# Order of the sums, row length of the stores and partitions of a small load in an eight-core layer kernel

## The chip, the cores and the metric
The kernel runs on all 8 cores of one Trainium2 chip. Every core does the same work on its own eighth of the 8192 tokens (1024 tokens), with no exchange between cores. The metric is the device time of the slowest core in microseconds; lower is better.

## The reference
The input x has shape (2, 4096, 2048), float32. Two steps, each followed by a layer norm:

```
y = ((x @ W_b_rank @ W_b_state) butterfly A_factors) @ W_c_rank @ W_c_model + D_vec * x
x = layernorm(x + y)
wq = clip(round(w / s), -1, 1) * s,  s = mean(|w|) + 1e-8      for w = W_up, W_gate, W_down
x = layernorm(x + (silu(x @ wq_up.T) * (x @ wq_gate.T)) @ wq_down.T)
```

W_up and W_gate are 8192 x 2048, W_down is 2048 x 8192, all float32. Ternary quantisation needs the mean of |w| over the whole matrix before the first element can be quantised.

## The kernel before
Each weight matrix is stored as 64 chunks of 128 x 2048 float32 (1 MB). Chunks are numbered 0 to 63 for up, 64 to 127 for gate, 128 to 191 for down. Each matrix is read twice: once for the sum of |w|, once to be quantised.

**First stage.** SyncE (SP) loads the 64 chunks of w_up into eight slots in turn (`slot[0]` to `slot[7]`), mixed with the eight tiles of u (`slot[8 + t]`, 128 tokens x 2048). ScalarE and VectorE share the sums of |w_up| (`w_sum`, split by `on_vector`). At the same time the small matrices of the first step are folded on TensorE (`wcm_s`, `h_s`, `g2t_s` hold operands), and for each tile t: TensorE transposes it (L337), ScalarE copies the transposes to `ufm`, TensorE multiplies (L348, L361), GpSimd scales by D_vec + 1 (L259), VectorE adds and takes the statistics, and the normalised tile is transposed into `s_fm`. The unnormalised tile stays in `slot[8 + t]` as residual. The sums order the chunks so that chunks 0 to 7 are still in `slot[0]` to `slot[7]` at the end.

**Up and gate.** TensorE does 32 matmuls of 128x512 for each of chunks 0 to 127 (L397), alternating over four PSUM tensors. VectorE quantises each chunk in two passes (L646, L649): chunks 0 to 7 from the slots, the rest from three buffers `stq` that SP loads on its queue; chunk n waits until chunk n - 3 is multiplied, since there are three `tern` buffers. ScalarE applies the silu to each up chunk (L514), which frees the PSUM tensor for chunk n + 4. Between the silus it sums |w_gate| and then |w_down| (`chunk_sum(j)`, L495), j = 0 to 127, from two buffers `sts` that it loads itself on its own queue; a buffer's next load is issued right after its sum. The loop over n does one silu and then one sum, and two sums where n is in `twice`. Sum 63 is needed by VectorE after it quantised chunk 61 (L682), sum 127 after chunk 125. Ahead of chunk 62 TensorE waits for silu 60 and makes the total (L368).

**The residual.** GpSimd stores `slot[8 + t]` to memory (`s_scr`), four DMAs per tile (L268), once chunk 3t + 2 is multiplied. The silu of chunk 32 + 4t overwrites that slot and waits for the store. SP loads the residual back in four blocks of 512 columns, z0 to z3, at chunks 133, 140, 150 and 181, in the same queue as the loads for VectorE.

**Down and end.** Chunks 128 to 191 are multiplied (L406) in four blocks of 16. VectorE adds each finished block to its residual block (L655), which ScalarE has normalised (L523). The last block goes tile by tile: VectorE takes the statistics, ScalarE and VectorE write the parts of `ost[t]` (L531, L701), SP stores each tile in two halves (L229).

The order of each engine is written out by hand; only semaphores tie the engines together.

Of the kernel before, what the change touches and what calls it, by code (L numbers as in the profile page):

```python
# [7 lines left out]
F32, BF16 = mybir.dt.float32, mybir.dt.bfloat16  # L8
# [5 lines left out]
TT = 8  # L14
D = 2048
# [8 lines left out]
def build_core():  # L24
    nc = bass.Bass("TRN2", target_bir_lowering=False, dynamic_dma_scratch_size=8192)
# [2 lines left out]
    wb_in = nc.dram_tensor("w_b_rank", [128, DC * 64], F32, kind="ExternalInput").ap()  # L28
    ax_in = nc.dram_tensor("a_x_sel", [16, 512], F32, kind="ExternalInput").ap()
    wcb_in = nc.dram_tensor("w_c_rank_b_state", [128, 256], F32, kind="ExternalInput").ap()  # L30
    wcm_in = nc.dram_tensor("w_c_model", [64, D], F32, kind="ExternalInput").ap()
    dvec_in = nc.dram_tensor("d_vec", [1, D], F32, kind="ExternalInput").ap()
    wu_in = nc.dram_tensor("w_up", [EC, 128, CH], F32, kind="ExternalInput").ap()
    wg_in = nc.dram_tensor("w_gate", [EC, 128, CH], F32, kind="ExternalInput").ap()
    wd_in = nc.dram_tensor("w_down", [EC, 128, CH], F32, kind="ExternalInput").ap()
    ident_in = nc.dram_tensor("ident", [128, 128], F32, kind="ExternalInput").ap()
    out = nc.dram_tensor("out", [T, D], F32, kind="ExternalOutput").ap()
    s_scr = nc.dram_tensor("s_scr", [4, 128, TT, 512], F32)

    es = ExitStack()  # L40
    EN = es.enter_context
# [72 lines left out]
    with ExitStack() as s:  # L114
        axsel_s = s.enter_context(nc.sbuf_tensor("axsel_s", [16, 512], F32))
        dv_s = s.enter_context(nc.sbuf_tensor("dv_s", [1, D], F32))
        a01_s = s.enter_context(nc.sbuf_tensor("a01_s", [16, 32], F32))
        a23_s = s.enter_context(nc.sbuf_tensor("a23_s", [16, 32], F32))
        hi_s = s.enter_context(nc.sbuf_tensor("hi_s", [16, 256], F32))
        lo_s = s.enter_context(nc.sbuf_tensor("lo_s", [16, 256], F32))  # L120
        lox_s = s.enter_context(nc.sbuf_tensor("lox_s", [128, 256], F32))
        m_s = s.enter_context(nc.sbuf_tensor("m_s", [128, 512], F32))
        wcb_s = s.enter_context(nc.sbuf_tensor("wcb_s", [128, 256], F32))
        wcm_s = s.enter_context(nc.sbuf_tensor("wcm_s", [64, D], F32))
        h_s = s.enter_context(nc.sbuf_tensor("h_s", [128, 128], F32))
        g2t_s = s.enter_context(nc.sbuf_tensor("g2t_s", [64, 64], F32))
    with ExitStack() as s:
        z0 = s.enter_context(nc.sbuf_tensor("z0", [128, TT * 512], F32))
        z1 = s.enter_context(nc.sbuf_tensor("z1", [128, TT * 512], F32))
# [44 lines left out]
        return i + RES if i < EC - RES else i - (EC - RES)  # L174

    def on_vector(i):
        return i % 6 in (2, 4) if i < 6 * TT else i % 2 == 0

    vec = [i for i in range(EC - 2) if on_vector(i)]
    sca = [i for i in range(EC - 2) if not on_vector(i)]  # L180
# [8 lines left out]
    with nc.Block() as block:  # L189

        @block.sync
        def _(e):
            def load_u(t):
                e.dma_start(out=slot[8 + t][:], in_=u_in[128 * t:128 * (t + 1), :]).then_inc(d_u[t], 16)

            for i in range(EC):
                if i == 1:
                    load_u(0)
                if i % 6 == 0 and 0 < i < 6 * TT:
                    load_u(i // 6)  # L200
                if i >= 8:
                    sum_waits(e, i - 8)
                if i < EC - 1:
                    e.dma_start(out=slot[i % 8][:], in_=wu_in[sum_chunk(i)]).then_inc(d_w[i % 8], 16)
            for q in range(4):
                e.dma_start(out=slot[7][:, 512 * q:512 * (q + 1)],
                            in_=wu_in[7][:, 512 * q:512 * (q + 1)]).then_inc(d_l[q], 16)
            for n in range(RES, 3 * EC):
                if n == RES:
                    e.wait_ge(t_y, 4 * TT)  # L210
                    e.wait_ge(t_sT, 2 * TT)
                    e.wait_ge(t_r, TT)
                if n >= RES + 3:
                    e.wait_ge(v_q, v_q_of(n - 3))
                e.dma_start(out=stq[n % 3][:], in_=chunk_src(n)).then_inc(d_q[n % 3], 16)

                if n == 133:
                    e.wait_ge(*mm_done(127))
                    e.dma_start(out=z0[:], in_=s_scr[0].rearrange("p t x -> p (t x)")).then_inc(d_z[0], 16)
                if n == 140:  # L220
                    e.dma_start(out=z1[:], in_=s_scr[1].rearrange("p t x -> p (t x)")).then_inc(d_z[1], 16)
                if n == 150:
                    e.wait_ge(a_st, 2 * EC)
                    e.dma_start(out=z2[:], in_=s_scr[2].rearrange("p t x -> p (t x)")).then_inc(d_z[2], 16)
                if n == 181:
                    e.wait_ge(*mm_done(177))
                    e.dma_start(out=z3[:], in_=s_scr[3].rearrange("p t x -> p (t x)")).then_inc(d_z[3], 16)
            def store(t, half):
                e.dma_start(out=out[128 * t:128 * (t + 1), 1024 * half:1024 * (half + 1)],  # L229
                            in_=ost[t][:, 1024 * half:1024 * (half + 1)]).then_inc(d_out, 16)  # L230

            for t in range(TT):
                if t < TT - 2:
                    e.wait_ge(a_o, 3 * (t + 1))
                    store(t, 1)
                    e.wait_ge(v_o, t + 1)
                    store(t, 0)
                else:
                    u = t - (TT - 2)
                    e.wait_ge(v_o, TT - 2 + 2 * (u + 1))  # L240
                    store(t, 0)
                    e.wait_ge(a_o, 3 * (TT - 2) + 2 * (u + 1))
                    store(t, 1)
            e.wait_ge(d_out, 2 * 16 * TT)


        @block.gpsimd
        def _(e):
            e.memset(ones[:], 1.0).then_inc(p_ones, 1)
            e.wait_ge(d_ident, 16)  # L250
            e.tensor_copy(out=identb[:], in_=ident[:]).then_inc(p_idb, 1)
            e.wait_ge(d_wb, 16)
            e.tensor_copy(out=wbq[:], in_=wbf[:]).then_inc(p_wbq, 1)
            for t in range(TT):
                for q in range(4):
                    if t == 0:
                        e.wait_ge(v_dv, q + 1)
                    e.wait_ge(t_ut, 4 * t + q + 1)
                    e.tensor_tensor(out=slot[8 + t][:, 512 * q:512 * (q + 1)],  # L259
                                    in0=slot[8 + t][:, 512 * q:512 * (q + 1)],  # L260
                                    in1=dvb[:, 512 * q:512 * (q + 1)], op=ALU.mult).then_inc(p_z, 1)

            e.wait_ge(v_h, 3)
            for t in range(TT):
                e.wait_ge(v_z, 4 * (t + 1))
                e.wait_ge(*mm_done(3 * t + 2))
                for n in range(4):
                    e.dma_start(out=s_scr[n, :, t, :],  # L268
                                in_=slot[8 + t][:, 512 * n:512 * (n + 1)]).then_inc(d_st[t], 16)


        @block.tensor
        def _(e):
# [20 lines left out]
            for half in range(2):  # L294
                for ch in range(2):
# [4 lines left out]
            dv_row(2)  # L300
            dv_row(3)
            e.wait_ge(v_fold, 7)
            e.matmul(ps_y[0][0:64, 0:64], h_s[:, 0:64], wbsT_s[:, 0:64], start=True, stop=False)
            e.matmul(ps_y[0][0:64, 0:64], h_s[:, 64:128], wbsT_s[:, 64:128],
                     start=False, stop=True).then_inc(t_fold, 1)
            e.wait_ge(d_wcm, 16)
            for k in range(4):
                e.wait_ge(v_fold, 8 if k < 2 else 7 + k)
                e.matmul((ps_f, ps_f2)[k % 2][0:64, 0:512], g2t_s[:], wcm_s[:, 512 * k:512 * (k + 1)],  # L309
                         start=True, stop=True).then_inc(t_fold, 1)  # L310
            e.wait_ge(d_ident, 16)

# [121 lines left out]
        def _(e):  # L434
# [20 lines left out]
                           [:, 8 * half:8 * (half + 1), 128 * t:128 * (t + 1)],  # L455
                           in_=ps_s[half][:].rearrange("p (c x) -> p c x", x=128)).then_inc(a_sT, 1)

            w_sum(0)
            w_sum(1)
            for t in range(TT):  # L460
                for q in range(4):
                    k = 4 * t + q
# [4 lines left out]
                if t:  # L467
                    s_copies(t - 1)
                    w_sum(6 * t)
                    w_sum(6 * t + 1)  # L470
                w_sum(6 * t + 3)
                e.wait_ge(v_ve, t + 1)
                e.activation(out=sqv[:, t:t + 1], in_=sqv[:, t:t + 1], func=AF.Sqrt).then_inc(a_sq, 1)
                w_sum(6 * t + 5)
# [62 lines left out]
        def _(e):  # L537
# [47 lines left out]
            for t in range(TT):  # L585
# [11 lines left out]
                for n in range(4):  # L597
# [182 lines left out]
```

## Time and profile before

| | |
|---|---|
| median of 3 runs | 1596.72 us (1596.49 to 1599.15) |
| profiled execution | 1597.27 us |
| its span on the slowest core | 1595.7 us |
| spans of the 8 cores | 1587.6 to 1595.7 us |
| PE busy | 1416.8 us (89%) |
| DVE busy | 949.7 us (60%) |
| ACT busy | 484.4 us (30%) |
| POOL busy | 62.7 us (4%) |
| DMA | 430.22 MB, mean 270 GB/s |

PE is TensorE, PEld its weight loads, DVE VectorE, ACT ScalarE, POOL GpSimd; a name with q (SPq, ACTq) is the engine's issue of a DMA. Busy time is the time in which an engine had an instruction in work. The span runs from the first to the last instruction of a core; the time of the run is a little longer. All times in the trace count from the start of the span. The granted clock is a share of 2.4 GHz.

### The profile page before, as it was taken

What the parts mean: (1) busy time and instruction counts of PE and PEld (TensorE: products, weight loads), DVE (VectorE), ACT (ScalarE), POOL (GpSimd) and SP (SyncE); (2) the same over time, 40 slices, a digit from 0 to 9 for tenths busy, and PEclk for the clock granted to TensorE, in tenths of its full rate; (3) what the DMA queues carried; (4) which work ended last, traced back from release to release, by engine and by line L of the source; (5) the groups of instructions that cost most, each with busy time, mean ns of one, the idle gap of its engine ahead of it and who ended that gap; (6) DMA issues with size and microseconds to landing.
All of it is one profiled execution on the core that took longest, in us unless ns stands there. A gap on an engine that the chain in (4) does not pass through costs nothing.

```text
span 1595.7 us, 17224 instructions; the slowest of 8 cores (1587.6 to 1595.7 us)
## 1 busy us (share of the span) xinstructions
PE 1416.8 (89%) x6600; PEld 656.3 (41%) x6600; DVE 949.7 (60%) x726; ACT 484.4 (30%) x525; POOL 62.7 (4%) x71
## 2 busy tenths in 40 slices
PE   7333209999989999999999999999999999999997
PEld 3222104444434444444444444444444444444443
DVE  2854536554454555456676667766655655755675
ACT  2656433443344555543333333300011010000104
POOL 1222100111000000000000000000000000000000
PEclk9666559999999999999999999999999999999999
DMA  9999996899999999999999999944445544444546
GB/s 289 338 339 337 342 333 214 271 313 314 317 333 307 331 329 331 331 317 338 337 338 337 336 336 333 334 168 158 171 172 211 189 169 145 157 158 155 196 151 211
DMA packets 61794, 430.22 MB, mean 270 GB/s; under 512 B 7105, under 2 KB 7361, under 8 KB 12113
## 3 DMA queue, kind: packets, MB, share of 16 engines
q1 hardware_dynamic: 40176, 285.23, 52.9%
q10 hardware_dynamic: 18978, 135.51, 25.8%
q0 software_dynamic: 2560, 8.39, 1.4%
q8 instruction: 53, 0.87, 0.2%
q14 instruction: 27, 0.22, 0.1%
HBM read 412.33 MB, written 16.78 MB: 269 GB/s over the span
## 4 chain that ended last, share of the span: by engine, by line
PE 63%; DMA 28%; ACT 4%; DVE 2%; issue 1%; SPq 0%; ACTq 0%; DVEq 0%
PE ps L397 33%; PE ps L406 27%; DMA sts<-w_gate 19%; DMA slot<-w_up 4%; ACT sts L495 4%; DMA slot<-u 3%; PE ps_u L337 1%; DMA dv_s<-d_vec 1%; DVE bnst L599 1%; DVE acc_u L582 1%; PE ps_u L279 0%; PE ps_f L309 0%; DMA sts<-w_down 0%; DVE slot L595 0%; PE ps_r L348 0%
## 5 line engine op out<-in xcount | busy, mean ns | idle before, releaser
L397 PE MATMUL ps<-s_fm,tern 128*128 128x512 bf16 x4096 | 891.4, 381 | 11.1 <-ACT hid L514 9.2
L397 PEld LDWEIGHTS ps<-s_fm,tern 128*128 128x128 bf16 x4096 | 401.7, 98 | 499.6 <-issue 22.0
L646 DVE TENSOR_SCALAR tern<-stq,hc 128x2048 bf16<-128x2048 f32 x180 | 231.5, 1286 | 463.8 <-PE ps L397 252.1
L649 DVE SCALAR_TENSOR_TENSOR tern<-stq,hc,tern 128x2048 bf16<-128x2048 f32 x180 | 423.3, 2352 | 19.5 <-DVE tern L646 0.9
L406 PE MATMUL ps<-tern,hid 128*128 128x512 bf16 x1920 | 414.7, 379 | 0.0
L495 ACT ACTIVATE sts<-sts 128x2048 f32<-128x2048 f32 x128 | 244.5, 1910 | 397.2 <-DMA sts<-w_down 229.3
L406 PEld LDWEIGHTS ps<-tern,hid 128*128 128x128 bf16 x1920 | 187.8, 98 | 226.8 <-issue 0.5
L523 ACT ACTIVATE z<-z,nmr,rstd 128x512 f32<-128x512 f32 x32 | 23.0, 800 | 440.2 <-DMA z<-s_scr 440.2
L337 PE MATMUL ps_u<-ident_s,slot 128*128 128x128 f32 x128 | 30.5, 418 | 75.4 <-DMA slot<-u 70.5
L514 ACT ACTIVATE hid<-ps,hc 128x1024 bf16<-128x1024 f32 x64 | 71.3, 1113 | 66.9 <-PE ps L397 42.4
L448 ACT ACTIVATE slot<-slot 128x2048 f32<-128x2048 f32 x36 | 68.6, 1911 | 50.1 <-DMA slot<-w_up 50.1
L687 DVE SCALAR_TENSOR_TENSOR hid<-ps,hc,hid 128x1024 bf16<-128x1024 f32 x64 | 81.8, 1278 | 0.0
L582 DVE TENSOR_REDUCE acc_u<-slot 128x1 f32<-128x2048 f32 x23 | 52.5, 2282 | 27.1 <-DMA slot<-w_up 27.1
L337 PEld LDWEIGHTS ps_u<-ident_s,slot 128*128 128x128 f32 x128 | 24.2, 219 | 82.7 <-issue 82.1
L373 PE MATMUL ps_r<-acc_u,ones 128*128 128x68 f32 x2 | 0.7, 436 | 51.9 <-DVE acc_u L625 51.9
L259 POOL TENSOR_TENSOR slot<-slot,dvb 128x512 f32<-128x512 f32 x32 | 40.6, 1297 | 106.0 <-PE ps_u L337 106.0
L590 DVE CAST rb<-ps_r 64x128 bf16<-64x128 f32 x8 | 2.3, 282 | 47.5 <-PE ps_r L348 47.5
L268 POOL DMA_DIRECT2D s_scr<-slot x32 | 20.4, 644 | 218.7 <-PE ps L397 218.7
L466 ACT CAST ufm<-ps_u 128x512 bf16<-128x512 f32 x32 | 18.6, 584 | 32.2 <-PE ps_u L337 32.2
L406 PE MATMUL ps<-ternx,hid 128*128 128x512 bf16 x128 | 27.8, 379 | 0.0
L595 DVE TENSOR_TENSOR slot<-slot,ps_y 128x512 f32<-128x512 f32 x32 | 20.7, 684 | 9.2 <-PE ps_y L361 7.8
L655 DVE SCALAR_TENSOR_TENSOR z<-ps,hc,z 128x512 f32<-128x512 f32 x32 | 22.1, 746 | 6.7 <-PE ps L406 6.7
(82 smaller groups left out, 307.5 us busy)
## 6 DMA issues: line engine op xcount, KB each, us to landing
sts<-w_gate ACTq DMA_DIRECT2D x64, 1024.0 KB, 10.8
stq<-w_gate SPq DMA_DIRECT2D x64, 1024.0 KB, 9.6
sts<-w_down ACTq DMA_DIRECT2D x64, 1024.0 KB, 9.3
stq<-w_down SPq DMA_DIRECT2D x64, 1024.0 KB, 4.8
slot<-w_up SPq DMA_DIRECT2D x63, 1024.0 KB, 22.4
stq<-w_up SPq DMA_DIRECT2D x56, 1024.0 KB, 12.5
slot<-u SPq DMA_DIRECT2D x8, 1024.0 KB, 27.5
s_scr<-slot POOLq DMA_DIRECT2D x32, 256.0 KB, 13.6
```

The source lines that it names most:

```text
L259: e.tensor_tensor(out=slot[8 + t][:, 512 * q:512 * (q + 1)], in0=slot[8 + t][:, 512 * q:512 * (q + 1)], in1=dvb[:, 512 * q:512 * (q + 1)], ...
L337: tp = e.transpose(ps_u[k % 2][:, 128 * j:128 * (j + 1)], slot[8 + t][:, 128 * c:128 * (c + 1)], ident[:])
L397: mm = e.matmul(pp[:, 512 * h:512 * (h + 1)], tern[n % 3][:, 128 * c:128 * (c + 1)], s_fm[:, T * c + 512 * h:T * c + 512 * (h + 1)], start ...
L406: mm = e.matmul(ps[t // 2][:, 512 * (t % 2):512 * (t % 2 + 1)], hid[:, T * (4 * g + k) + 128 * t:T * (4 * g + k) + 128 * (t + 1)], tern_of ...
L448: e.activation(out=(w if i < EC - RES else junk)[:], in_=w[:], func=AF.Abs, accum_out=acc_u[:, i:i + 1]).then_inc(a_wst, 1)
L495: e.activation(out=sts[j % 2][:], in_=sts[j % 2][:], func=AF.Abs, accum_out=acc_s[:, j:j + 1]).then_inc(a_st, 1)
L514: e.activation(out=hid[:, T * n:T * (n + 1)], in_=ps[n % 4][:], func=AF.Silu, scale=col(0, 2)).then_inc(a_silu, 1)
L523: e.activation(out=zb[b][:, 512 * t:512 * (t + 1)], in_=zb[b][:, 512 * t:512 * (t + 1)], func=AF.Identity, scale=rstd1[:, t:t + 1], bias=n ...
L582: e.tensor_reduce(out=acc_u[:, i:i + 1], in_=slot[i % 8][:], axis=AXX, op=ALU.add, apply_absolute_value=True).then_inc(v_st, 1)
L646: e.tensor_scalar(out=dst[:, lo:hi], in0=src[:, lo:hi], scalar1=col(m, 1), scalar2=None, op0=ALU.is_lt).then_inc(v_qa, 1)
L649: e.scalar_tensor_tensor(out=dst[:, lo:hi], in0=src[:, lo:hi], scalar=col(m, 0), in1=dst[:, lo:hi], op0=ALU.is_gt, op1=ALU.subtract).then_ ...
L687: e.scalar_tensor_tensor(out=hid[:, T * i:T * (i + 1)], in0=ps[i % 4][:], scalar=col(1, 2), in1=hid[:, T * i:T * (i + 1)], op0=ALU.mult, o ...
```

## The change
- ScalarE's sums: sums 0 and 1 run before the first silu, two sums follow each of silus 0 to 6, none follows silus 16, 28, 40 and 52, one follows every other. Before, two followed silus 20, 27, 34, 41, 48 and 55.
- In the first stage ScalarE does sums 0 to 3 ahead of its first tile; sum 2 was VectorE's.
- The residual goes to `z_scr`, a tile at a time in one DMA with rows of 8 KB, once chunk 6t + 9 is multiplied. The blocks are read back in pieces of 2 KB.
- Output tiles 0 to 6 are stored whole, only tile 7 in halves.
- w_c_model is laid out on 128 partitions by the host; its two halves meet a g2t that stands twice on 128 partitions.

```diff
-    wcm_in = nc.dram_tensor("w_c_model", [64, D], F32, kind="ExternalInput").ap()
+    wcm_in = nc.dram_tensor("w_c_model", [128, D // 2], F32, kind="ExternalInput").ap()
-    s_scr = nc.dram_tensor("s_scr", [4, 128, TT, 512], F32)
+    z_scr = nc.dram_tensor("z_scr", [TT, 128, D], F32)
...
-        return i % 6 in (2, 4) if i < 6 * TT else i % 2 == 0
+        return i == 4 or i > 6 and (i % 6 in (2, 4) if i < 6 * TT else i % 2 == 0)
...
+            def load_z(n):
+                e.dma_start(out=zb[n][:].rearrange("p (t x) -> p t x", x=512),
+                            in_=z_scr[:, :, 512 * n:512 * (n + 1)].rearrange("t p x -> p t x")).then_inc(d_z[n], 16)
...
-                    e.dma_start(out=z0[:], in_=s_scr[0].rearrange("p t x -> p (t x)")).then_inc(d_z[0], 16)
+                    load_z(0)
...
-            for t in range(TT):
-                if t < TT - 2:
-                    e.wait_ge(a_o, 3 * (t + 1))
-                    store(t, 1)
-                    e.wait_ge(v_o, t + 1)
-                    store(t, 0)
...
+            for t in range(TT - 1):
+                e.wait_ge(a_o, 3 * (t + 1) if t < TT - 2 else 3 * (TT - 2) + 2)
+                e.wait_ge(v_o, t + 1 if t < TT - 2 else TT)
+                e.dma_start(out=out[128 * t:128 * (t + 1), :], in_=ost[t][:]).then_inc(d_out, 16)
+            for half in range(2):
+                if half:
+                    e.wait_ge(a_o, 3 * (TT - 2) + 4)
                 else:
...
+                    e.wait_ge(v_o, TT + 2)
+                e.dma_start(out=out[128 * (TT - 1):128 * TT, 1024 * half:1024 * (half + 1)],
+                            in_=ost[TT - 1][:, 1024 * half:1024 * (half + 1)]).then_inc(d_out, 16)
...
-                e.wait_ge(*mm_done(3 * t + 2))
-                for n in range(4):
-                    e.dma_start(out=s_scr[n, :, t, :],
-                                in_=slot[8 + t][:, 512 * n:512 * (n + 1)]).then_inc(d_st[t], 16)
+                e.wait_ge(*mm_done(6 * t + 9))
+                e.dma_start(out=z_scr[t], in_=slot[8 + t][:]).then_inc(d_st[t], 16)
...
-            e.matmul(ps_y[0][0:64, 0:64], h_s[:, 0:64], wbsT_s[:, 0:64], start=True, stop=False)
+            e.matmul(ps_y[0][:, 0:64], h_s[:, 0:128], wbsT_s[:, 0:64], start=True, stop=False)
...
-            w_sum(0)
-            w_sum(1)
+            for i in range(4):
+                w_sum(i)
...
-            twice = (20, 27, 34, 41, 48, 55)
-            j = 0
+            twice, none = range(7), (16, 28, 40, 52)
+            chunk_sum(0)
+            chunk_sum(1)
+            j = 2
...
-                for _ in range(2 if n in twice else 1):
+                for _ in range(2 if n in twice else 0 if n in none else 1):
...
-            e.tensor_copy(out=h_s[:], in_=ps_r[:, 0:128]).then_inc(v_fold, 1)
+            e.tensor_copy(out=h_s[:].rearrange("p (k d m) -> p k d m", k=2, d=2),
+                          in_=ps_r[:, 0:128].rearrange("p (k m) -> p k m", k=2).unsqueeze(2)
+                          .to_broadcast([128, 2, 2, 64])).then_inc(v_fold, 1)
...
-                w_sum(6 * t + 2)
+                if t:
+                    w_sum(6 * t + 2)
```

## Rows read from the trace of the kernel before

**Rows 1.** Spans of the cores: us, mean granted clock of TensorE.
```profile
core 0: 1595.7 us, clock 0.943
...
core 3: 1594.5 us, clock 0.943
```

**Rows 2.** Groups of instructions, core 0: count, busy us, mean ns, idle before and its releasers.
```profile
L397 PE MATMUL ps<-s_fm,tern 128*128 128x512 bf16 x4096 | 891.4, 381 | 11.1 <-ACT hid L514 9.2 <-DVE tern L649 1.9
L649 DVE SCALAR_TENSOR_TENSOR tern<-stq,hc,tern 128x2048 bf16<-128x2048 f32 x180 | 423.3, 2352 | 19.5 <-DVE tern L646 0.9
```

**Rows 3.** Matmuls by line, core 0: ns min/median/max, first and last start.
```profile
L397 PE MATMUL ps<-s_fm,tern x4096: 376/379/634, 240.3 to 1143.1; 128*128 128x512 bf16 x196
...
L406 PE MATMUL ps<-ternx,hid x128: 379/379/379, 1557.9 to 1585.3; 128*128 128x512 bf16 x128
```

**Rows 4.** The same for core 3.
```profile
L397 PE MATMUL ps<-s_fm,tern x4096: 376/379/634, 243.1 to 1141.4; 128*128 128x512 bf16 x196
...
L406 PE MATMUL ps<-ternx,hid x128: 379/379/379, 1556.2 to 1583.6; 128*128 128x512 bf16 x128
```

**Rows 5.** Stretches, core 0: length, busy by engine, granted clock, DMA share, GB/s.
```profile
4.00:40.00 36.00, 28.23 (x78) 13.80 (x78) 11.94 (x23) 9.53 (x11) 6.80 (x7) 0.96 1.00 312
40.00:240.00 200.00, 54.74 (x375) 39.99 (x374) 110.20 (x138) 104.91 (x130) 35.09 (x28) 0.60 1.00 338
250.00:290.00 40.00, 40.00 (x187) 18.17 (x186) 23.34 (x13) 19.30 (x19) 5.11 (x8) 1.00 0.52 181
290.00:450.00 160.00, 156.63 (x725) 70.38 (x723) 79.67 (x44) 62.05 (x61) 15.27 (x24) 1.00 1.00 313
450.00:650.00 200.00, 194.20 (x892) 87.47 (x891) 103.53 (x58) 98.71 (x96) 0.00 (x0) 0.98 0.99 327
650.00:690.00 40.00, 37.60 (x169) 16.69 (x167) 20.75 (x15) 20.21 (x20) 0.00 (x0) 0.96 0.95 311
```

**Rows 6.** Timeline, core 0, 250 to 290: start, us, instruction, idle before.
```profile
252.35 1.90 ACT L495 ACTIVATE sts<-sts 128x2048 f32<-128x2048 f32 x1
...
254.42 0.33 ACTq L490 DMA_DIRECT2D sts<-w_gate  x1
...
263.83 1.29 DVE L646 TENSOR_SCALAR tern<-slot,hc 128x2048 bf16<-128x2048 f32 x1 [3.16 <-PE ps L397]
...
288.37 0.33 SPq L215 DMA_DIRECT2D stq<-w_up  x1
```

**Rows 7.** Timeline, core 0, at the longest gap of TensorE.
```profile
472.45 1.11 ACT L514 ACTIVATE hid<-ps,hc 128x1024 bf16<-128x1024 f32 x1 [0.51 <-ACT sts L495]
...
473.82 26.40 PE L397 MATMUL ps<-s_fm,tern 128*128 128x512 bf16 x113 [5.80 <-ACT hid L514]
```

**Rows 8.** Timeline, core 0, at the end of the up stage.
```profile
674.83 0.22 DVE L682 TENSOR_REDUCE accr<-acc_s 128x1 f32<-128x64 f32 x1 [8.66 <-ACT sts L495]
...
684.07 1.11 ACT L514 ACTIVATE hid<-ps,hc 128x1024 bf16<-128x1024 f32 x1 [0.57 <-ACT sts L495]
```

**Rows 9.** A stretch as in rows 5, around the longest gap.
```profile
470.00:480.00 10.00, 6.18 (x21) 2.39 (x22) 3.18 (x2) 5.66 (x6) 0.00 (x0) 0.66 1.01 339
```

**Rows 10.** DMA issues, core 0: count, KB each, median us to landing.
```profile
sts<-w_gate ACTq DMA_DIRECT2D x64, 1024.0 KB, 10.8
...
s_scr<-slot POOLq DMA_DIRECT2D x32, 256.0 KB, 13.6
z<-s_scr SPq DMA_DIRECT2D x4, 2048.0 KB, 11.8
out<-ost SPq DMA_DIRECT2D x16, 512.0 KB, 4.3
...
wcm_s<-w_c_model ACTq DMA_DIRECT2D x1, 512.0 KB, 19.0
wbf<-w_b_rank ACTq DMA_DIRECT2D x1, 512.0 KB, 21.9
```

**Rows 11.** A stretch as in rows 5, while the output is stored.
```profile
1574.00:1594.00 20.00, 11.69 (x55) 5.06 (x52) 13.09 (x36) 11.38 (x20) 0.00 (x0) 0.91 1.00 340
```

More of the change, by code:

```diff
@@ L123, in build_core @@
         wcb_s = s.enter_context(nc.sbuf_tensor("wcb_s", [128, 256], F32))
-        wcm_s = s.enter_context(nc.sbuf_tensor("wcm_s", [64, D], F32))
-        h_s = s.enter_context(nc.sbuf_tensor("h_s", [128, 128], F32))
-        g2t_s = s.enter_context(nc.sbuf_tensor("g2t_s", [64, 64], F32))
+        wcm_s = s.enter_context(nc.sbuf_tensor("wcm_s", [128, D // 2], F32))
+        h_s = s.enter_context(nc.sbuf_tensor("h_s", [128, 256], F32))
+        g2t_s = s.enter_context(nc.sbuf_tensor("g2t_s", [128, 64], F32))
     with ExitStack() as s:
@@ L218, in _ @@
                     e.wait_ge(*mm_done(127))
-                    e.dma_start(out=z0[:], in_=s_scr[0].rearrange("p t x -> p (t x)")).then_inc(d_z[0], 16)
+                    load_z(0)
                 if n == 140:
-                    e.dma_start(out=z1[:], in_=s_scr[1].rearrange("p t x -> p (t x)")).then_inc(d_z[1], 16)
+                    load_z(1)
                 if n == 150:
                     e.wait_ge(a_st, 2 * EC)
-                    e.dma_start(out=z2[:], in_=s_scr[2].rearrange("p t x -> p (t x)")).then_inc(d_z[2], 16)
+                    load_z(2)
                 if n == 181:
                     e.wait_ge(*mm_done(177))
[L227 to L230, printed above, removed]
-            for t in range(TT):
-                if t < TT - 2:
-                    e.wait_ge(a_o, 3 * (t + 1))
-                    store(t, 1)
-                    e.wait_ge(v_o, t + 1)
-                    store(t, 0)
-                else:
[L239 to L244, printed above, removed]
+                    load_z(3)
+            for t in range(TT - 1):
[5 more added lines that the diff above has]
+                    e.wait_ge(a_o, 3 * (TT - 2) + 4)
+                else:
+                    e.wait_ge(v_o, TT + 2)
+                e.dma_start(out=out[128 * (TT - 1):128 * TT, 1024 * half:1024 * (half + 1)],
+                            in_=ost[TT - 1][:, 1024 * half:1024 * (half + 1)]).then_inc(d_out, 16)
+            e.wait_ge(d_out, 16 * (TT + 1))
         @block.gpsimd
@@ L302, in _ @@
             e.wait_ge(v_fold, 7)
-            e.matmul(ps_y[0][0:64, 0:64], h_s[:, 0:64], wbsT_s[:, 0:64], start=True, stop=False)
-            e.matmul(ps_y[0][0:64, 0:64], h_s[:, 64:128], wbsT_s[:, 64:128],
+            e.matmul(ps_y[0][:, 0:64], h_s[:, 0:128], wbsT_s[:, 0:64], start=True, stop=False)
+            e.matmul(ps_y[0][:, 0:64], h_s[:, 128:256], wbsT_s[:, 64:128],
                      start=False, stop=True).then_inc(t_fold, 1)
@@ L308, in _ @@
                 e.wait_ge(v_fold, 8 if k < 2 else 7 + k)
-                e.matmul((ps_f, ps_f2)[k % 2][0:64, 0:512], g2t_s[:], wcm_s[:, 512 * k:512 * (k + 1)],
+                e.matmul((ps_f, ps_f2)[k % 2][0:64, 0:512], g2t_s[64 * (k // 2):64 * (k // 2 + 1), :],
+                         wcm_s[64 * (k // 2):64 * (k // 2 + 1), 512 * (k % 2):512 * (k % 2 + 1)],
                          start=True, stop=True).then_inc(t_fold, 1)
@@ L470, in _ @@
                     w_sum(6 * t + 1)
-                w_sum(6 * t + 3)
+                    w_sum(6 * t + 3)
                 e.wait_ge(v_ve, t + 1)
@@ L512, in _ @@
                     if n >= 32 and n % 4 == 0:
-                        e.wait_ge(d_st[n // 4 - 8], 64)
+                        e.wait_ge(d_st[n // 4 - 8], 16)
                     e.activation(out=hid[:, T * n:T * (n + 1)], in_=ps[n % 4][:], func=AF.Silu,
                                  scale=col(0, 2)).then_inc(a_silu, 1)
-                for _ in range(2 if n in twice else 1):
+                for _ in range(2 if n in twice else 0 if n in none else 1):
                     if j < 2 * EC:
@@ L573, in _ @@
             e.wait_ge(t_fold, 5)
-            e.tensor_copy(out=g2t_s[:], in_=ps_y[0][0:64, 0:64]).then_inc(v_fold, 1)
+            e.tensor_copy(out=g2t_s[:], in_=ps_y[0][:, 0:64]).then_inc(v_fold, 1)
             for k in range(4):
@@ L767 @@
         "w_c_rank_b_state": np.ascontiguousarray(np.concatenate([wcr, by_partition(wbs_t)], 1)),
-        "w_c_model": np.ascontiguousarray(np.asarray(L0_attn_W_c_model, np.float32)),
+        "w_c_model": np.ascontiguousarray(np.asarray(L0_attn_W_c_model, np.float32).reshape(64, 2, D // 2)
+                                          .transpose(1, 0, 2).reshape(128, D // 2)),
         "d_vec": np.ascontiguousarray(np.asarray(L0_attn_D_vec, np.float32).reshape(1, D)),
```

## The prediction
> **What bounds the kernel now.** I read the list of cores first [rows 1]: core 0 ends last and core 3 is 1.2 us behind it, at the same clock; both matter, because they lose time in different places. The costliest groups [rows 2] name TensorE: 4096 matmuls of the up and gate chunks, and only 11.1 us of idle in front of them, nearly all of it ended by ScalarE's silu (L514).
>
> From first to last start of the matmuls [rows 3]: the down matmuls run without a gap, (1585.3 - 1143.1) / 2048 = 215.9 ns each, so a chunk of 32 takes 6.91 us and all 6144 take 1326.6 us. Core 0 needs 1585.3 + 0.2 - 240.3 = 1345.2 us, that is 18.6 more. The first three chunks end at 263.83, where VectorE's next quantisation is released [rows 6]: 23.5 us from 240.3 instead of 96 x 215.9 ns = 20.7, 2.8 us at the start that nothing here touches. **15.8 us remain** as loss in the feed-forward stages of core 0. The same for core 3 [rows 4]: 1583.6 + 0.2 - 243.1 = 1340.7, less 1326.6 and 2.8, gives **11.3 us**.
>
> Where they are: the matmul at 473.82 waited 5.80 us for the silu before it [rows 7], which ScalarE started at 472.45 since it first had to wait for the chunk of w_gate that it sums. The granted clock in that stretch is 0.66 [rows 9], 2.4 GHz for part of it and 1.2 for the rest, so the gap costs more than its length. At the end of the up stage silu 60 starts at 684.07 and VectorE waits 8.66 us for the 64th sum [rows 8]; chunk 62 cannot start until both are done. ScalarE takes silus and sums strictly in turn, so a late DMA makes a late silu.
>
> What makes the DMA late is in rows 5. The DMA share is 1.00 from 4 to 240 us, only 0.52 (181 GB/s) from 250 to 290, then 1.00, 0.99 and 0.95 until 690, at 313, 327 and 311 GB/s, mean 320. Steady work asks for one chunk for VectorE and one for ScalarE in 6.91 us, 2 x 1.049 MB / 6.91 = 304 GB/s; eight stores of 1.049 MB and six extra sums lie on top of it. A debt builds up from 290 on, while (340 - 181) x 40 us = 6.4 MB, six chunks, went unused just before.
>
> **The sums (main term).** The new order runs sums 0 and 1 before the first silu and two after each of silus 0 to 6, and none after 16, 28, 40 and 52. ScalarE can't do two in 6.91 us: a sum starts at 252.35, the next load is issued at 254.42, so one buffer costs 2.4 us with its issue, and with two buffers in flight each 1 MB load shares the DMA engines. I estimate a cycle of 7.9 us for two sums: 2.4 us alone, then both share 340 GB/s, with about 2 us of latency (a 512 KB output store lands in 4.3 us [rows 10], of which 1.5 are bytes). The silu fits in the wait. After seven silus ScalarE is 7 us late, where TensorE waits for silu n only at chunk n + 4, three chunks (20.7 us) after it is ready, less the 1.11 us of the silu [rows 8]: no gap. Sums 0 and 1 may delay silu 0 by some 3 us, under the same cover.
>
> By 288 us before had done 6 sums, one a chunk from 252.35 [rows 6]; after has done about 11.6. Count from 288.37, where VectorE's loads start again [rows 6], to silu 60. Before: 66 - 6 = 60 sums, 55 quantised chunks, 7 stores, 122 chunks, 127.9 MB in 396 us, 323 GB/s, against 320 in rows 5, so the count holds. After: before silu 60 stand 2 + 14 + 53 - 4 = 65 sums, so 53.4 sums, 55 chunks, 8 stores = 116.4 chunks, 122.1 MB; at 320 GB/s 381 us, silu 60 at about 670. TensorE without gaps reaches chunk 62 at 240.3 + 2.8 + 62 x 6.91 = 671.5, so it must start by 670.4. This is just enough on core 0; core 3 starts 2.8 us later. The 64th sum now lies after silu 58 instead of 57; it is due on VectorE before the quantisation of chunk 62, 1.29 us [rows 6] and 2.35 [rows 2], so by 671.5 - 3.8 = 667.7, and comes at about 655 to 665.
>
> In between: from silu 7 to 51 demand is 304 + 25 (a store each 41 us) - 13 (a pause in twelve) = 316 GB/s against 313 measured with stores; the lag hardly grows. From 52 to 60 it is 304 against 327. I take all losses but 1 us as gone, bounds 0 and 8 us left.
>
> **The residual stores** move from chunks 2, 5, ..., 23 to 9, 15, ..., 51. The first was released by chunk 2, at 263.83 [rows 6], in the free stretch; now all eight are in the full one, which the count above holds. POOL has nothing else behind them. The silu of chunk 32 + 4t waits for store t: the last store is released at 240.3 + 2.8 + 52 x 6.91 = 602, its reader (silu 60) comes at 664, against 13.6 us to land [rows 10]. Cost nothing. Thinner spacing leaves VectorE's stream at most one rival store at a time.
>
> **The residual loads** now read 2 KB pieces, 1024 of them in 2 MB. They took 11.8 us [rows 10]. The nearest row for 2 KB rows is the old store: four of 256 KB in about 14 us, 75 GB/s, which would make 28 us. The next quantiser load is issued 6.7 us after the first residual load on the same SP queue; VectorE needs it 17 us later and TensorE 10 us after that, so up to about 30 us for the residual load costs nothing. Bounds 11.8 to 28 us: nothing; ScalarE normalises the first block from chunk 133 on and it is read at chunk 145, twelve chunks or 83 us later, which hides its own wait.
> The nearest rule is in the Trainium skill, DMA: Bandwidth & Descriptors, Latency and other measured facts: rows at pitches of large powers of two slow HBM copies, 164 GB/s at 2 MiB and 103 at 4 MiB. The pieces of one partition now lie 1 MiB apart; by its worst figure a load would take 20 us, an estimate from that page, still hidden. No run so far shows it.
>
> **w_c_model on 128 partitions.** Its 512 KB landed in 19.0 us, w_b_rank, 128 partitions and the same size, in 21.9 [rows 10]: no sign of a slow transfer. But 4 to 40 us moved 312 GB/s, and 40 to 240 us 338 [rows 5]: 26 x 36 / 338 = 2.8 us short, which small transfers share. Bounds 0 to -2.8, I take 0. The wider h_s copy and weight load add some 0.3 us to the fold, which ends under a DMA stream that is busy to 240 us. Sum 2 on ScalarE instead of VectorE and sum 3 earlier cost nothing: ScalarE has no other work there before the first transposes, and if it were late, the stream of w_up still sets the start.
> The Trainium skill (SBUF — State Buffer, Door 1: The DMA port swizzle) says that partitions 0 to 63 reach only half the DMA ports. By it the old load would run at half of that page's 436 GB/s, 218, 2.4 us instead of 1.5, and the start would come about 0.9 us earlier, an estimate by that page; the landing row doesn't show it.
>
> **The tail.** DMA is at 1.00 and 340 GB/s from 1574 to 1594 [rows 11], so the output stores are limited by bandwidth. A whole tile waits for its later half, 0.6 to 0.7 us. Bounds 0 to +0.7, I take +0.3.
>
> **Sum.** Core 3: 1594.5 - 11.3 + 1 + 0.3 = 1584.5; core 0: 1595.7 - 15.8 + 1 + 0.3 = 1581.2. Core 3 ends last. The profiled execution took 1597.27, 1.6 above its span: 1586.1. The median of the runs, 1596.72, lies 0.55 below: **1585.5 us**, 0.7% faster.
>
> **Rivals.**
> A. The limit only moves. If bandwidth stays at 313 GB/s to the end, 122.1 MB take 390 us, silu 60 comes at 678 instead of 670: 8 us, and 2 of slow clock after it. Core 0: 1581.2 + 9 = 1590, time 1591. For it: margin 0 on core 0. Against it: 327 GB/s without stores.
> B. No change. The sums have only two buffers; if the loads in the free stretch land no faster than the median of 10.8 us [rows 10], two sums a silu are not reached and the debt of rows 5 stays. Time 1595 to 1598. Against it: the DMA is half free there, and 6 chunks fit.
> C. Slower. Residual loads over 30 us hold up the SP queue, and VectorE's chunks with it, four times. Each microsecond above 30 costs four; from 33 us on the gain of 11 is eaten, at 38 us the time is 1585.5 + 32 = 1617. For it: 1024 small pieces; against it: even the store's pace makes 28.
> D. Better: w_c_model gives 2.8 us and nothing is left over: 1581.
>
> **Numbers.** Forecast 65% (own range 1582 to 1589), A 16%, B 10%, C 4%, D 5%. Two in a thousand, 3.2 us, is what can be told from no change. Faster: forecast, A, D = 0.86; same (B) 0.10; slower (C) 0.04. The range takes in D and most of A: 1580 to 1592.
>
> **What would show it.** DMA share near 0.9 or more from 250 to 290 and about 11 sums by 288; no matmul of L397 idle over 1 us before 650 and clock 1.00 through 470 to 480; VectorE's wait at L682 (line moved) near 0; the last matmul start at 243.1 + 2.8 + 1326.6 - 0.2 = 1572 on core 3. Wrong would be: a gap at chunk 62 that stays above 3 us (then A), residual loads above 30 us with waits on w_down chunks behind them (then C), starts of the first matmul that shift by more than 1 us, or a last store over 11 us after the last matmul.

## The result, and the profile after

Over all 21 runs of each kernel the changed one takes **1591.11 us** (median) and the kernel before 1596.77 us. Some executions of either kernel are disturbed by a lower clock of whole dies; without them the medians are **1589.9 us** (17 runs) and 1596.8 us (19 runs), and all ratios are taken that way: 0.9956 of the time, 95% interval 0.9946 to 0.9967. The change saves 6.9 us where 11.2 were forecast, and 1589.9 lies just outside the prediction's own range of 1582 to 1589. The profiled execution took 1593.74 us, the third slowest of the 17. Its list of cores, the answer to [rows 1], with the slowest core and the fastest:

```profile
core 4: 1581.3 us, clock 0.946
...
core 7: 1592.2 us, clock 0.942
```

The mean span of the eight cores went from 1591.5 to 1585.3 us, the longest from 1595.7 to 1592.2. Note the 11 us between core 4 and core 7: they do the same work, so something costs one core and spares another. It isn't tied to the core: in the 17 runs each of the eight cores ends last at least once, and the longest span is 1589.0 us on average, so the 1592.2 of core 7 is an unlucky one. The mean over the cores is steadier, 1585.3 us here and 1585.5 over the 17. The group of matmuls of the slowest core, and matmuls by line, as in [rows 2] and [rows 3] (count, busy, mean ns, idle before; then ns min/median/max, first and last start):

```profile
L395 PE MATMUL ps<-s_fm,tern 128*128 128x512 bf16 x4096 | 889.2, 380 | 11.5 <-ACT hid L514 9.5
```

```profile
L395 PE MATMUL ps<-s_fm,tern x4096: 376/379/631, 242.4 to 1140.7; 128*128 128x512 bf16 x196
...
L404 PE MATMUL ps<-ternx,hid x128: 379/379/379, 1555.5 to 1582.9; 128*128 128x512 bf16 x128
```

By the prediction's own method the loss of core 7 is 1582.9 + 0.2 - 242.4 - 1326.6 - 2.8 = 11.3 us, and what follows the last start is 1592.2 - 1582.9 = 9.3 us. The same for all cores, 0 to 7, from one profiled execution of each kernel:

| | before | after |
|---|---|---|
| first matmul, mean | 241.0 | 240.8 |
| loss by core | 15.8, 11.0, 10.4, 11.3, 7.2, 9.7, 8.2, 8.7 | 3.8, 6.9, 0.6, 6.9, -0.3, 7.1, 7.7, 11.3 |
| loss, mean | 10.3 | 5.5 |
| after the last start, mean | 11.0 | 9.8 |

Cores 2 and 4 do what was forecast for all. A loss can fall below zero, since the 2.8 us are core 0's of the kernel before and not every core loses as much at its start (core 7 after: 265.31 - 242.35 - 20.7 = 2.2). The others still lose, in another place than before. The stretches of core 7, columns as in [rows 5]:

```profile
4.00:40.00 36.00, 27.24 (x74) 13.29 (x75) 11.23 (x22) 11.64 (x13) 6.26 (x6) 0.97 1.00 323
...
250.00:290.00 40.00, 40.00 (x187) 18.12 (x186) 25.31 (x15) 24.17 (x25) 0.00 (x0) 1.00 0.65 228
290.00:450.00 160.00, 150.47 (x687) 67.33 (x685) 76.39 (x42) 74.69 (x72) 2.87 (x3) 0.97 0.98 322
450.00:650.00 200.00, 200.00 (x928) 90.70 (x927) 105.51 (x58) 83.38 (x83) 4.88 (x5) 1.00 0.94 318
650.00:690.00 40.00, 40.00 (x189) 18.30 (x187) 22.25 (x16) 18.02 (x18) 0.00 (x0) 1.00 0.87 307
```

Read the first number of busy time, TensorE's: from 450 on it has no gap (200.00 of 200.00, clock 1.00), where [rows 5] had 194.20 and 37.60. The whole loss now lies between 290 and 450, 9.5 us idle and some slow clock (0.97). The timeline of core 7 there (start, us, instruction, idle before and its releaser):

```profile
289.84 54.06 SPq L219 DMA_DIRECT2D stq<-w_up  x7
...
290.04 1.11 ACT L514 ACTIVATE hid<-ps,hc 128x1024 bf16<-128x1024 f32 x1 [0.51 <-ACT sts L493]
...
299.99 1.11 ACT L514 ACTIVATE hid<-ps,hc 128x1024 bf16<-128x1024 f32 x1 [0.51 <-PE ps L395]
...
313.13 1.11 ACT L514 ACTIVATE hid<-ps,hc 128x1024 bf16<-128x1024 f32 x1 [0.51 <-ACT sts L493]
314.13 0.93 POOL L266 DMA_DIRECT2D z_scr<-slot  x1 [140.03 <-PE ps L395]
...
326.26 1.91 ACT L493 ACTIVATE sts<-sts 128x2048 f32<-128x2048 f32 x1 [7.54 <-DMA sts<-w_gate]
...
328.77 1.11 ACT L514 ACTIVATE hid<-ps,hc 128x1024 bf16<-128x1024 f32 x1 [0.51 <-ACT sts L493]
330.14 5.19 PE L395 MATMUL ps<-s_fm,tern 128*128 128x512 bf16 x12 [8.57 <-ACT hid L514]
```

The four silus (L514) are silus 4 to 7. TensorE makes one ready every 6.91 us. Silus 0 to 5 start at 257.35, 264.20, 271.78, 280.64, 290.04 and 299.99: four intervals of 8.2 us on average, then one of 10.0. The next two are 13.1 and 15.6 us, since at 289.84 SP's loads of w_up have begun again and at 314.13 the first residual store joins them. The sum at 326.26 waited 7.54 us for its w_gate chunk. Silu 7 was ready at 299.84 and starts 28.9 us later; TensorE waits 8.57 us for it. TensorE can do without a silu for 20.7 - 1.11 = 19.6 us after it is ready, and that accounts for the cores one by one: silu 7 is 16.3 us late on core 4, which has no gap, 21.3 on core 0 (gap of 2.0 us at chunk 11), 23.9 on core 1 (4.6), 26.1 on core 6 (6.8) and 28.9 on core 7 (8.6). On every core that loses, the silu gaps lie at 314 to 342 us, before chunks 10 to 14.

### The profile page after: what moved, and what is told of

It is laid out like the page before. It is cut to its first block, busy times and chain, and to the rows that moved or that the text cites. A ratio compares the mean times of both kernels' runs of the same rounds, so it can differ in the third digit from the quotient of the medians.

```text
span 1592.2 us, 17194 instructions; the slowest of 8 cores (1581.3 to 1592.2 us)
## 1 busy us (share of the span) xinstructions
PE 1415.8 (89%) x6600; PEld 658.0 (41%) x6600; DVE 947.1 (59%) x725; ACT 484.4 (30%) x527; POOL 50.0 (3%) x47
## 4 chain that ended last, share of the span: by engine, by line
PE 80%; DMA 16%; ACT 2%; DVE 1%; issue 1%; SPq 0%; ACTq 0%; DVEq 0%
PE ps L395 51%; PE ps L404 28%; DMA slot<-w_up 6%; DMA slot<-u 5%; DMA sts<-w_gate 5%; ACT sts L493 1%; PE ps_u L335 1%; DVE acc_u L584 0%; ACT slot L446 0%; DVE bnst L601 0%; PE ps_r L346 0%; SPq L204 0%; DVE slot L597 0%; PE ps_s L320 0%; DVE z L658 0%
## 5 line engine op out<-in xcount | busy, mean ns | idle before, releaser
L514 ACT ACTIVATE hid<-ps,hc 128x1024 bf16<-128x1024 f32 x64 | 71.2, 1114 | 148.0 <-PE ps L395 134.9
L493 ACT ACTIVATION_READ_ACCUMULATOR sts<-sts 128x1 f32 x128 | 24.0, 187 | 0.0
## 6 DMA issues: line engine op xcount, KB each, us to landing
sts<-w_gate ACTq DMA_DIRECT2D x64, 1024.0 KB, 10.6
stq<-w_up SPq DMA_DIRECT2D x56, 1024.0 KB, 11.4
```

What stands on the lines that cost most here:

```text
L493: e.activation(out=sts[j % 2][:], in_=sts[j % 2][:], func=AF.Abs, accum_out=acc_s[:, j:j + 1]).then_inc(a_st, 1)
```

## The experiments

Ten kernels. Each ratio is to the kernel before on the same chip; loss is the measure above, from one profiled execution, mean over the cores. The first two cross the parts of the change.

**e1: only the new order of the sums**, all else as before.
```
-            twice = (20, 27, 34, 41, 48, 55)
-            j = 0
+            twice, none = range(7), (16, 28, 40, 52)
+            chunk_sum(0)
+            chunk_sum(1)
+            j = 2
...
-                for _ in range(2 if n in twice else 1):
+                for _ in range(2 if n in twice else 0 if n in none else 1):
```


> The kernel before with only the new order of ScalarE's sums; stores, output tiles, w_c_model and the first stage are as before. Theory 1 (the sums carry the whole middle-of-the-kernel effect; seven double sums in a row run past 288 us, where VectorE's loads restart, and make silus 6 and 7 late): the gaps at 410 to 480 and at chunk 62 are gone, a gap of 3 to 9 us at chunk 10 to 12 (310 to 330 us) appears, tail near 11 us as before; ratio 0.996 to 0.999. Theory 2 (the gap at chunk 11 of the changed kernel comes from the residual store that its new schedule releases at 314 us): here the stores run at chunks 2, 5, 8, so the gap sits elsewhere or is spread, and is no smaller. Theory 3 (the gain came from the longer rows of the stores, not from the order): ratio 1.000 or above.

Measured: 1603.01 us against 1593.88, ratio 1.0062 [1.0050, 1.0075]: slower. Loss 19.2 us. Stretches and then the timeline of its core 0:

```profile
250.00:290.00 40.00, 39.79 (x183) 18.13 (x185) 22.21 (x14) 23.70 (x24) 5.11 (x8) 1.00 0.83 265
290.00:450.00 160.00, 145.29 (x641) 64.73 (x653) 75.25 (x42) 67.00 (x65) 15.42 (x24) 0.96 0.96 318
450.00:650.00 200.00, 199.00 (x909) 90.69 (x927) 105.47 (x59) 90.66 (x89) 0.00 (x0) 1.00 0.90 311
```

```profile
303.91 2.57 POOL L268 DMA_DIRECT2D s_scr<-slot  x4 [18.15 <-PE ps L397]
...
309.23 5.28 PE L397 MATMUL ps<-s_fm,tern 128*128 128x512 bf16 x12 [5.86 <-ACT hid L516]
...
324.90 1.44 PE L397 MATMUL ps<-s_fm,tern 128*128 128x512 bf16 x3 [5.75 <-ACT hid L516]
```

All of the loss moved to 300 to 340. The stores, still due from chunk 2 on, fall among the doubled sums. The late gaps are gone and 450 to 650 has share to spare (0.90 beside 0.99 in [rows 5]), where it buys nothing.

**e2: all of the change but the order of the sums.**
```
-            twice, none = range(7), (16, 28, 40, 52)
-            chunk_sum(0)
-            chunk_sum(1)
-            j = 2
+            twice = (20, 27, 34, 41, 48, 55)
+            j = 0
...
-                for _ in range(2 if n in twice else 0 if n in none else 1):
+                for _ in range(2 if n in twice else 1):
```


> The changed kernel with the old order of ScalarE's sums (double after 20, 27, ..., 55, none before the first silu). Theory 1: the gap near 470 us is back, perhaps smaller since the stores are spread, no gap at 310 to 330, DMA share 0.5 from 250 to 290; tail 9.8 us; ratio 0.996 to 1.000. Theory 3: ratio 0.995 or lower, as the whole change.

Measured: 1603.43 us, 1.0063 [1.0048, 1.0077]: slower as well. Loss 19.2 us. Core 0:

```profile
250.00:290.00 40.00, 39.79 (x183) 18.17 (x186) 23.52 (x13) 19.20 (x19) 0.00 (x0) 1.00 0.36 133
290.00:450.00 160.00, 159.21 (x728) 72.56 (x742) 83.69 (x46) 68.81 (x67) 3.85 (x4) 1.00 0.97 322
450.00:650.00 200.00, 186.79 (x833) 83.55 (x848) 97.77 (x54) 88.11 (x86) 3.91 (x4) 0.97 0.99 318
```

```profile
610.74 0.98 POOL L266 DMA_DIRECT2D z_scr<-slot  x1 [42.12 <-PE ps L395]
620.33 1.91 ACT L493 ACTIVATE sts<-sts 128x2048 f32<-128x2048 f32 x1 [6.06 <-DMA sts<-w_gate]
...
624.21 1.87 PE L395 MATMUL ps<-s_fm,tern 128*128 128x512 bf16 x4 [7.11 <-ACT hid L512]
```

The free stretch is used still less (133 GB/s against 181 in [rows 5]), because the stores that filled a part of it have left, and the debt shows between 515 and 690. So with the old order the later stores cost. Each half alone is 0.6% slower and both together are 0.4% faster: parts can't be added when they draw on the same free bandwidth. No theory had both right: the gaps fell where theory 1 put them in e1 and later than it said in e2, but the losses were larger, and the ratios (0.996 to 1.000 expected) were missed. The ratio of e1 is the one that theory 3, the longer rows, allowed; v4 below shows that the rows aren't the reason.

**e3, e4: the changed kernel with five and with four doubled silus** in place of seven, and fewer pauses later.
```
-            twice, none = range(7), (16, 28, 40, 52)
+            twice, none = range(5), (16, 40)      # e3
+            twice, none = range(4), (28,)         # e4
```


> The changed kernel with double sums after silus 0 to 4 only and pauses after 16 and 40 only, so that the 64th sum lies after the same silu. Theory 1: silus 6 and 7 come 5 to 10 us earlier, the gap at chunks 10 to 12 is gone or under 1 us on most cores, nothing new later since ScalarE was idle 3.9 us after each silu from 640 us on; ratio 0.992 to 0.993. Theory 2 (the store at chunk 9 makes the gap): the gap stays, ratio 0.995 to 0.996. Theory 4 (the debt only moves): new gaps near 470 us, ratio 0.996 or more.

> The changed kernel with double sums after silus 0 to 3 only and one pause, after 28. Theory 1: no gap at 310 to 330, ratio 0.992 to 0.993 like the run with five; if the debt comes back instead, small gaps at 400 to 480 and ratio 0.994.

Measured: e3 1581.90 us, 0.9929 [0.9915, 0.9942]; e4 1581.66 us, 0.9929 [0.9915, 0.9942]. Loss is below zero on every core of both (-1.9 to -0.1). Group of e4's slowest core, then stretches of its core 0, then silus 6 and 7 of core 0:

```profile
L395 PE MATMUL ps<-s_fm,tern 128*128 128x512 bf16 x4096 | 886.7, 380 | 1.9 <-DVE tern L652 1.9
```

```profile
250.00:290.00 40.00, 39.79 (x183) 18.13 (x186) 22.80 (x14) 27.23 (x27) 0.00 (x0) 1.00 0.77 266
290.00:450.00 160.00, 159.21 (x728) 72.50 (x741) 84.83 (x47) 72.08 (x70) 3.85 (x4) 1.00 0.99 327
450.00:650.00 200.00, 199.05 (x909) 90.69 (x927) 105.22 (x59) 90.46 (x88) 3.91 (x4) 1.00 0.99 327
650.00:690.00 40.00, 39.79 (x185) 18.31 (x187) 20.82 (x16) 18.58 (x18) 0.00 (x0) 1.00 0.97 318
```

```profile
293.33 1.11 ACT L514 ACTIVATE hid<-ps,hc 128x1024 bf16<-128x1024 f32 x1 [0.51 <-ACT sts L493]
...
300.42 1.11 ACT L514 ACTIVATE hid<-ps,hc 128x1024 bf16<-128x1024 f32 x1 [0.51 <-ACT sts L493]
```

"ACT hid" is gone from the group, and silu 7 of e4 is 0.8 to 8.9 us late over the cores (5.1 on core 0), where the changed kernel had 16.3 to 28.9. The doubles after silus 0 to 3 use the free stretch nearly as well, and those that fell after 288 are gone. This is the version that the experiments point to: 0.7% or 11 us below the kernel before, some 4 us more than the change gave.

**v1: e4 with the output stored in halves**, as before the change.
```
-                e.wait_ge(v_o, t + 1 if t < TT - 2 else TT)
-                e.dma_start(out=out[128 * t:128 * (t + 1), :], in_=ost[t][:]).then_inc(d_out, 16)
...
+                    e.wait_ge(a_o, 3 * (t + 1))
+                    store(t, 1)
+                    e.wait_ge(v_o, t + 1)
+                    store(t, 0)
...
```


> The version with double sums after silus 0 to 3 and one pause, with the output stored in halves again as in the kernel before. Theory T1 (8 KB rows store faster, which gave the changed kernel a tail of 9.8 us instead of 11.0 from the last matmul to the end): tail near 11 us on the mean of the cores, time 1 us longer than that version (ratio 0.9935). Theory T2 (the tail varies with how the cores' stores collide; the run with double sums after silus 0 to 3 had 11.2 us with whole tiles): tail 10 to 11.5, ratio 0.993 as before.

Measured: 1582.53 us, 0.9933 [0.9912, 0.9954]. What follows the last start is 11.4 us on average, the same as with whole tiles in e4. With whole tiles it is 10.6 us in e3, 10.7 in v4 and w1 and 11.4 in v2, so one profile is good to about 1 us here, and no difference between whole and half shows.

**v2: e4 with w_c_model on 64 partitions**, as before the change.
```
-    wcm_in = nc.dram_tensor("w_c_model", [128, D // 2], F32, kind="ExternalInput").ap()
+    wcm_in = nc.dram_tensor("w_c_model", [64, D], F32, kind="ExternalInput").ap()
...
```


> The same version with w_c_model on 64 partitions again. If the small load slows the first stage by the port rule, 4 to 40 us moves about 316 GB/s instead of 323 and the first matmul starts 0.5 to 1 us later on the mean of the cores (239.7 to 240.2 instead of 238.7), ratio 0.9935. If it does not matter: the same GB/s within 2 and the same start within 0.5 us.

Measured: 1582.06 us, 0.9931 [0.9913, 0.9950], no difference from e4. Between 4 and 40 us the eight cores moved 320.1 GB/s on average, 324.8 in e4. In the other kernels with 128 partitions it is 323.4 to 325.5, in the two others with 64 it is 315.9 and 320.1. Core 1 of v2:

```profile
4.00:40.00 36.00, 26.93 (x78) 13.05 (x78) 11.04 (x22) 11.64 (x13) 6.44 (x7) 1.00 1.00 314
```

and of e4:

```profile
4.00:40.00 36.00, 26.90 (x78) 13.20 (x78) 13.31 (x25) 11.64 (x13) 8.48 (x8) 0.99 0.99 326
```

4.7 x 36 / 338 = 0.5 us of streaming. The start of the matmuls (239.5 against 238.7) can't confirm it, since v1, with 128 partitions, also starts at 239.5.

**v3: e4 with the stores at their old times**, still a whole tile in 8 KB rows.
```
-                e.wait_ge(*mm_done(6 * t + 9))
+                e.wait_ge(*mm_done(3 * t + 2))
```


> The same version with the residual stores released by chunks 2, 5, ..., 23 again, still in rows of 8 KB. Theory P (every byte counts against the same stretch: stores between 264 and 411 us meet the double sums, and ScalarE gets too late): gaps of TensorE at 300 to 430 us, 5 to 15 us lost per core, ratio 0.998 to 1.003. Theory R (the spacing of the stores does not matter once the sums are placed well): no loss, ratio 0.993.

Measured: 1592.77 us, 0.9996 [0.9983, 1.0008]. All of e4's gain is gone; loss 8.6 us, in small gaps from 300 to 440, most of them after 340 us, when the doubled sums are past but the stores, issued between 260 and 418 us, still run beside both streams of loads. Group of its slowest core (some matmul records are missing), then the stretch of its core 0:

```profile
L395 PE MATMUL ps<-s_fm,tern 128*128 128x512 bf16 x4014 | 883.2, 379 | 16.4 <-ACT hid L514 9.7 <-DVE tern L652 2.3
```

```profile
290.00:450.00 160.00, 147.19 (x665) 65.25 (x678) 77.60 (x43) 64.59 (x64) 5.87 (x6) 1.00 0.99 319
```

With four doubles the store times alone are worth 11 us.

**v4: e4 with the old form of the residual**: four stores of 256 KB in 2 KB rows, read back in 16 KB rows, at the new times.
```
-                e.dma_start(out=z_scr[t], in_=slot[8 + t][:]).then_inc(d_st[t], 16)
+                for n in range(4):
+                    e.dma_start(out=s_scr[n, :, t, :],
+                                in_=slot[8 + t][:, 512 * n:512 * (n + 1)]).then_inc(d_st[t], 16)
...
```


> The same version with the residual stored in four DMAs a tile with rows of 2 KB and read back in rows of 16 KB, at the new times (after chunks 9, 15, ..., 51). If the longer rows of the store matter: 290 to 450 us moves 315 GB/s instead of 326, gaps of 2 to 8 us on some cores, ratio 0.995 to 0.998. If only its times matter: no loss, ratio 0.993; the residual loads land in 10 to 12 us either way.

Measured: 1581.56 us, 0.9925 [0.9906, 0.9944], no loss. The form of the rows is worth nothing, their time all.

**v5: the changed kernel with its seven doubles, stores at chunks 18, 23, ..., 53.**
```
-                e.wait_ge(*mm_done(6 * t + 9))
+                e.wait_ge(*mm_done(5 * t + 18))
```


> The changed kernel, with its seven double sums, and the residual stores released by chunks 18, 23, ..., 53 instead of 9, 15, ..., 51; no store is under way at 310 to 330 us. Theory 1 (the double sums after silus 5 and 6 run into VectorE's loads, which restart at 288 us, and are enough for the gap): silu 7 still starts after 315 us, a gap of 2 to 6 us at chunks 10 to 12, ratio 0.994 to 0.996. Theory 2 (the store released at 314 us makes it): no gap there, silu 7 by 312 us, ratio 0.993.

Measured: 1586.90 us, 0.9951 [0.9939, 0.9962]. Loss 2.4 us, half of the changed kernel's 5.5. The first store is at 378.4 us on core 0, and still TensorE has a gap of 4.2 us there, up to 320.8; seven of the eight cores have one gap, which ends between 318 and 323:

```profile
L395 PE MATMUL ps<-s_fm,tern 128*128 128x512 bf16 x4096 | 888.4, 380 | 6.2 <-ACT hid L514 4.2 <-DVE tern L652 1.9
```

Seven doubles make a gap without any store near, at nearly the same lateness: silu 7 is 18.8 to 23.5 us late, 21.7 on average, against 22.4 in the changed kernel. What v5 lacks is the second gap: with the store beside it silu 8 comes 9.6 to 10.7 us after silu 7 on cores 0, 1, 3 and 5 of the changed kernel, and they wait once more, 2.0 to 3.6 us; here it comes 4.7 to 5.5 us after. That is 1.4 us as a mean of eight cores. The times don't confirm a price of the store: the ratios are 0.9956 and 0.9951, on two sets of runs in which the kernel before took 1596.8 and 1593.8 us.

**w1: no leading sums, six doubles.**
```
-            twice, none = range(7), (16, 28, 40, 52)
-            chunk_sum(0)
-            chunk_sum(1)
-            j = 2
+            twice, none = range(6), (28,)
+            j = 0
```


> The changed kernel without the two sums ahead of the first silu, with double sums after silus 0 to 5 and one pause after 28; the 64th sum lies after silu 58 as in the changed kernel. If what counts is how many sums are done before VectorE's loads restart, the start of the first silu falls by 3 us and by 288 us 9 to 10 sums are done instead of 10 to 12; small gaps of 0 to 2 us at 310 to 330, ratio 0.993 to 0.9945. If the two leading sums matter by themselves (they issue two loads in the otherwise idle 248 to 256 us): DMA under 240 GB/s from 250 to 290 and ratio 0.995 or more.

Measured: 1582.22 us, 0.9926 [0.9913, 0.9938], loss at most 0.8 us on a core, 9 or 10 sums begun by 288 us. From 250 to 290 us it moves 237 GB/s on average, where e4 moves 263: the rate falls as the second reading said, the time doesn't. Six doubles are harmless if silu 0 isn't late to begin with; the gaps that I expected at 310 to 330 did not come, and three cores have one of about 1 us at chunk 62 (670 us).

## Why the prediction was right or wrong

**What bounds the kernel, right.** The bandwidth debt from 290 us on, with the free stretch before it, was the cause: e2 enlarges the debt and loses 19.2 us late, e3 and e4 pay it off and lose nothing. In the changed kernel the gap of [rows 7] is gone too.

**About 11.6 sums by 288, nearly right.** 11 begun on core 0 and 10 on core 7, against 6 and 6 before. The rate from 250 to 290 rose to 228 to 273 GB/s, but the DMA share that I named as a sign (0.9) was not reached: 0.65 on core 7, 0.77 in e4, and that was enough.

**The failed step: "after seven silus ScalarE is 7 us late".** With the 3 us allowed for silu 0 that makes 10. It was 28.9 us late at silu 7 on core 7 and 16.3 to 26.1 on the others, where TensorE can do without it for 19.6. The term had three faults. The cycle of 7.9 us was 8.2 in the free stretch. It was applied to all seven doubles, though only those after silus 0 to 3 lie before 290; the cycles after silus 4, 5 and 6 took 10.0, 13.1 and 15.6 us, with w_up's loads and then the first store beside them. At 6.91 us a silu these three make 18.0 of the 28.9. (The first store is not needed for that: in v5 the cycles after silus 5 and 6 still take 11 to 14 us.) And silu 0 began late already: it was ready at about 251.5 (299.84 less seven times 6.91), and started at 257.35, 5.9 us late, after the two leading sums and a table load of 1.28 us. v5 shows that the doubles alone suffice for a gap; e3, e4 and w1 take a part of the lateness away at either end and the gap is gone.

**The count to silu 60, right as far as it can be seen.** Bandwidth was to allow silu 60 at about 670 and the last gap was to be gone. VectorE's reduction of the 64 sums and silu 60 of core 7:

```profile
668.03 0.21 DVE L685 TENSOR_REDUCE accr<-acc_s 128x1 f32<-128x64 f32 x1
...
678.22 1.11 ACT L514 ACTIVATE hid<-ps,hc 128x1024 bf16<-128x1024 f32 x1 [3.96 <-PE ps L395]
```

The reduction has no idle time before it, where [rows 8] has 8.66 us, and the silu waits for TensorE, not for a sum: core 7 is 11 us behind by then, and on core 0, which loses 3.8, silu 60 starts at 667.33, also after a wait for TensorE. There ScalarE waits about 3.9 us for TensorE at every silu, so the margin counted as thin was not the problem; the sign "no gap over 1 us before 650" failed at 330 instead. Rival A put the remaining loss at silu 60; the time is near its 1591, but by another mechanism, so it was not A.

**The residual stores, "cost nothing": wrong for a term that looked harmless.** The transfer time was hidden, as argued, but when they run decides the result: 11 us between e4 and v3. The count held them in the full stretch, yet I never asked what leaving them early would do once sums are drawn forward (e1, v3), nor that the store at chunk 9 would meet the last doubles (a second gap of 2.0 to 3.6 us on four cores, gone in v5).

**The residual loads, right.** The DMA issues of core 7 (count, KB each, median us to landing), beside [rows 10]:

```profile
z_scr<-slot POOLq DMA_DIRECT2D x8, 1024.0 KB, 14.1
z<-z_scr SPq DMA_DIRECT2D x4, 2048.0 KB, 11.2
out<-ost SPq DMA_DIRECT2D x7, 1024.0 KB, 4.0
out<-ost SPq DMA_DIRECT2D x2, 512.0 KB, 3.0
```

10 to 13.1 us over the cores, 10 to 13.8 before. Rival C needed 30. The estimate from the Trainium skill (DMA: Bandwidth & Descriptors, Latency and other measured facts), by its worst figure for strided copies, was 20 us. Pieces of 2 KB at 1 MiB within a partition read as fast as unbroken rows here; the trace doesn't show the slowdown for this pattern.

**w_c_model, 0 taken; at most 0.5.** By the Trainium skill (SBUF — State Buffer, Door 1: The DMA port swizzle) the estimate was 0.9 us. The rates of the first 36 us lean its way, 320 against 325 GB/s, at about half its size; in the time v2 shows nothing. Rival D's 2.8 us is out.

**The tail, +0.3 taken; -1.2 measured.** It is 9.8 instead of 11.0 us on average. v1 gives no sign that the whole tiles are its cause: with the same output code the tail is 9.8 us in the changed kernel, 10.2 in v3, 10.6 in e3 and 11.4 in e4. So a part of the -1.2 can be chance, no run took it apart, and the cause stays open.

**The sum.** On core 3, forecast to end at 1584.5, 1587.2 came: loss 5.9 above the forecast, start 1.3 earlier, tail 1.9 below forecast. The time of the profiled execution is set by core 7, at 11.3 us of loss. The sign, the place of the gain and the range of 1580 to 1592 held; of 11.2 us only 6.9 came, through the one lateness term. That the miss is no larger is partly luck: core 3 started 1.3 us earlier and its tail was 1.9 us shorter than forecast, for reasons that the prediction did not have.

## What to carry to other kernels

When work is drawn forward into a free stretch, work out the lateness step by step: each cycle priced with the traffic that runs beside it at that time, not with the rate of the first, and stop drawing forward before the competing stream starts again (here four or five doubles after two leading sums, or six without them, not seven). A transfer that nobody waits for still has a price: move it away from the stretch in which others catch up, and weigh such moves together, for alone either half of this change cost 0.6%.

## What the runs showed of the hardware

Rows of 2 KB or of 8 KB made no difference to a 1 MB store on GpSimd's queue beside two load streams (v4 against e4, 0.9925 and 0.9929). The slowest core changes from execution to execution. Cores with the same program lost from -0.3 to 11.3 us where the lateness lay close to the 19.6 us that TensorE can wait; where it lay well below (e4), they lost within 2 us of each other. I had taken the two slowest cores of one profile for the forecast, and the slowest of the next one was a third; a forecast is better made for the mean of the cores, with what the last one adds on top.
